# The second list of expert tiles in falling order, turned in blocks of pair, pair, single

## The edit

The second list is processed in falling order (tile 61 first, tile 0 last), so that its wholly empty tiles come first; these now point to 128 different rows each. The marks move from the first tile of each expert to the last one, and empty tiles have none of their own. The list is worked in groups: three single tiles, eleven times pair, pair, single, then two pairs. DVE transposes the pairs (48 tiles, before 40), PE the singles (23 tiles with the first list's 9, before 31). The gathers have ten places in place of six, and the two shares of a pair are computed together. At the first tiles ACT's copies and squares have a new order, PE does one expert tile before the first shares' inversion and aligns the last eight tiles of tokens one expert tile earlier, and DVE lays the sets in two halves and computes the row numbers ahead of the owners.

```diff
     UX = 4
-    UZ = 6
-    UD = 6
-    HOMES = (4, 5, 3, 1, 2, 0)
-    PAIRED = [n for n in range(FA + 3, NSEQ - 1) if (n - FA) % 3 == 0]
-    TURNED = [n for n in range(NSEQ) if n not in PAIRED and n - 1 not in PAIRED]
+    UZ = 12
+    UD = 8
+    UT = 3
+    UG = 6
+    SIZES = [1] * 3 + [2, 2, 1] * 11 + [2, 2]
+    STARTS = [FA + sum(SIZES[:k]) for k in range(len(SIZES))]
+    GROUP = [k for k in range(len(SIZES)) for _ in range(SIZES[k])]
+    assert sum(SIZES) == JB
+    BLOCKS = [k for k in range(len(SIZES)) if SIZES[k] > 1]
+    TURNED = [n for n in range(NSEQ) if n < FA or SIZES[GROUP[n - FA]] == 1]
+    HOMES = [9, 10, 11] + [(4, 5, 6, 7, 8, 0, 1, 2, 3, 9)[j % 10] for j in range(JB - 3)]
+    DPLACE = []
+    for k in BLOCKS:
+        to = DPLACE[-1][1] if DPLACE else 0
+        to += -to % SIZES[k]
+        DPLACE.append((to % UD, to + SIZES[k]))
     UY = 8
...
+        xin_more = flat[:, NT // 2 * C - UX * RW:NT // 2 * C].rearrange("p (h c) -> p h c", c=RW)
+        xinT_more = x[:, 2 * GT:2 * GT + UT, :].rearrange("p h (c n) -> p h c n", c=CH)
+        blocksT = [x[:, GT:2 * GT, :], work]
...
         def home(n):
-            return n % UX if n < FA else HOMES[(n - FA) % UZ]
+            return n % UX if n < FA else HOMES[n - FA]
+
+        def tiles_in(n, k=1):
+            h = home(n)
+            return xin[:, h:h + k, :] if h < 2 * UX else xin_more[:, h - 2 * UX:h - 2 * UX + k, :]
+
+        def tenant(n):
+            before = [m for m in range(n) if home(m) == home(n)]
+            return before[-1] if before else None
 
         def landed(n):
-            return (s_xi[n % UX], 16 * (n // UX + 1)) if n < FA else (s_zi[(n - FA) % UZ], 16 * ((n - FA) // UZ + 1))
-
-        def pair_of(n):
-            return PAIRED.index(n if n in PAIRED else n - 1)
+            if n < FA:
+                return s_xi[n % UX], 16 * (n // UX + 1)
+            k = GROUP[n - FA]
+            return s_zi[k % UG], 16 * sum(SIZES[k % UG:k + 1:UG])
+
+        def block_of(n):
+            return BLOCKS.index(GROUP[n - FA])
+
+        def blockT(n):
+            to = DPLACE[block_of(n)][0] + n - STARTS[GROUP[n - FA]]
+            return blocksT[to // UX], to % UX
+
+        def xinT_of(n):
+            return xinT[:, n % UX] if n < FA else xinT_more[:, (TURNED.index(n) - FA) % UT]
 
         def tileT(n, c):
             if n in TURNED:
-                return xinT[:, n % UX, c, :]
-            return pairT[:, (2 * pair_of(n) + (n not in PAIRED)) % UD, c * P:(c + 1) * P]
+                return xinT_of(n)[:, c, :]
+            where, at = blockT(n)
+            return where[:, at, c * P:(c + 1) * P]
...
-        SQUARED = [[], [16, 17], [18, 19], [20, 21, 22, 23], [24, 25, 26, 27, 28, 29, 30, 31]]
-        ALIGNED = [[], [22, 23], [], [24, 25, 26, 27, 28, 29, 30, 31]]
+        EARLY_SQUARES, MORE_SQUARES, LATE_SQUARES = range(TB, TB + 4), range(TB + 4, TB + 6), range(TB + 6, NT)
+        ALIGNED = [[], [22, 23], [24, 25, 26, 27, 28, 29, 30, 31]]
         LATE = (4, 5, 2, 3, 4, 5, 4, 5, 6, 4, 5, 6, 4, 5, 6, 4)
...
+                if n >= FA:
+                    if GROUP[n - FA] >= UG and n in STARTS:
+                        pool.wait_ge(*landed(STARTS[GROUP[n - FA] - UG]))
+                    was = tenant(n)
+                    if was is not None:
+                        if was in TURNED:
+                            pool.wait_ge(s_yt, TURNED.index(was) + 1)
+                        else:
+                            pool.wait_ge(s_dt, block_of(was) + 1)
+                        if was >= FA:
+                            pool.wait_ge(s_scale, was - FA + 2)
...
-            AHEAD += [min(n + UZ, NSEQ) for n in range(FA, NSEQ + 1)]
+            AHEAD += [min(n + min(9, 6 + (n - FA) // 3), NSEQ) for n in range(FA, NSEQ + 1)]
...
                 v.tensor_tensor(place, upto, total, ALU.subtract).then_inc(s_gt, 1)
                 ln[0] += 1
+                first_shares()
...
-                lnk(v.tensor_tensor(crossing, crossing, lastt[0:1, :], ALU.add))
+                lnk(v.scalar_tensor_tensor(crossing, crossing, -1.0, lastt[0:1, :], ALU.add, ALU.add))
                 along = spread(tiles[0:1, 0:1], [[1, JB], [0, E]])
                 lnk(v.tensor_tensor(one, along, spread(crossing[:, 0:1], [[0, JB], [1, E]]), ALU.is_equal))
                 lnk(v.tensor_reduce(marks, one, AX.X, ALU.max))
-                lnk(v.tensor_tensor(one, along, spread(tbeg[0:1, 0:1], [[0, JB], [1, E]]), ALU.is_equal))
+                lnk(v.tensor_tensor(one, along, spread(lastt[0:1, 0:1], [[0, JB], [1, E]]), ALU.is_equal))
                 lnk(v.tensor_reduce(owner[0:1, :], one, AX.X, ALU.max))
                 lnk(v.tensor_tensor(marks, marks, owner[0:1, :], ALU.max))
-                lnk(v.scalar_tensor_tensor(marks, tiles[0:1, :], tend[0:1, E - 1:E], marks, ALU.is_ge, ALU.max))
-                v.tensor_scalar(flags, marks, 16.0, None, ALU.mult).then_inc(s_mark, 1)
+                v.tensor_scalar(flags[:, ::-1], marks, 16.0, None, ALU.mult).then_inc(s_mark, 1)
...
+                n, i0 = KB // 2, h * KB // 2
+                lnk(v.tensor_tensor(sets[:, i0:i0 + n, 0, :], spread(partf[:, 0, i0:i0 + 1], [[1, n], [0, JB]]),
+                                    spread(tiles[:, 0:1], [[0, n], [1, JB]]), ALU.is_equal))
+                v.tensor_tensor(sets[:, i0:i0 + n, 1, :], sets[:, i0:i0 + n, 0, :],
+                                spread(numbers[:, i0:i0 + 1], [[1, n], [0, JB]]), ALU.mult).then_inc(s_numl, 1)
...
-                lnk(v.tensor_scalar(padset[:, E, :], tiles[:, :], tend[:, E - 1:E], None, ALU.is_ge))
-                v.tensor_scalar(padset[:, :, :], padset[:, :, :], lane[:, 0:1], None, ALU.mult).then_inc(s_oneh, 1)
+                lnk(v.scalar_tensor_tensor(padset[:, E, :], tiles[:, :], tend[:, E - 1:E], strays[:, :], ALU.is_ge, ALU.mult))
+                v.tensor_scalar(padset[:, 0:E, :], padset[:, 0:E, :], lane[:, 0:1], None, ALU.mult).then_inc(s_oneh, 1)
...
-                ins = v.tensor_copy(rows_ids[:, FA:NSEQ], later)
+                ins = v.tensor_copy(rows_ids[:, FA:NSEQ], later[:, ::-1])
...
+            def turn_block(n, k):
+
+                d = block_of(n)
+                at = DPLACE[d][0]
                 v.wait_ge(*landed(n))
-                v.wait_ge(*landed(n + 1))
-                if d >= UD:
-                    v.wait_ge(s_y, PAIRED[(d - UD) // 2] + 2)
+                if at + k > UX:
+                    v.wait_ge(s_y, FA)
+                before = [m for m in range(FA, n) if m not in TURNED and at <= DPLACE[block_of(m)][0] + m - STARTS[GROUP[m - FA]] < at + k]
+                if before:
+                    v.wait_ge(s_y, before[-1] + 1)
+                where, to0 = blockT(n)
                 for a in range(P // NB):
                     for g in range(P // NB):
-                        got = xin[NB * g:NB * (g + 1), home(n):home(n) + 2, 0:C].rearrange("p t (q a i) -> p t q a i", q=CH, i=NB)
-                        to = pairT[NB * a:NB * (a + 1), d % UD:d % UD + 2, :].rearrange("p t (q n) -> p t q n", q=CH)
+                        got = tiles_in(n, k)[NB * g:NB * (g + 1), :, 0:C].rearrange("p t (q a i) -> p t q a i", q=CH, i=NB)
+                        to = where[NB * a:NB * (a + 1), to0:to0 + k, :].rearrange("p t (q n) -> p t q n", q=CH)
                         ins = v.transpose(to[:, :, :, NB * g:NB * (g + 1)], got[:, :, :, a, :])
                 ins.then_inc(s_dt, 1)
 
-            def tile_share(n):
+            def block_shares(n, k):
 
                 j = n - FA
                 v.wait_ge(*landed(n))
-                v.wait_ge(s_scale, n - FA + 1)
-                lnk(v.tensor_tensor(part_scale[:, :], xin[:, home(n), C + 1:C + 2], kinds[:, 1, j:j + 1], ALU.mult))
-                v.scalar_tensor_tensor(scale[:, n:n + 1], xin[:, home(n), C:C + 1], kinds[:, 0, j:j + 1], part_scale[:, :],
-                                       ALU.mult, ALU.add).then_inc(s_scale, 1)
+                v.wait_ge(s_scale, j + 1)
+                kind = kinds[:, :, j:j + k].rearrange("p s j -> p j s")
+                lnk(v.tensor_tensor(part_scale[:, 0:k, :], tiles_in(n, k)[:, :, C:RW], kind, ALU.mult))
+                v.tensor_reduce(scale[:, n:n + k], part_scale[:, 0:k, :], AX.X, ALU.add).then_inc(s_scale, k)
 
...
             lay_first_shares()
             for t in (20, 21):
                 add_context(t)
-            first_shares()
             place_choices()
             for t in range(22, NT):
                 add_context(t)
             pad_places()
             lay_lanes(0)
+            scales(1)
             lay_lanes(1)
-            scales(1)
-            lay_members()
             pairs_of(1)
-            lay_numbers()
+            lay_sets(0)
+            lay_sets(1)
             pads()
+            ids()
             own_tiles()
-            ids()
             mark_tiles()
-            for n in range(FA, NSEQ):
-                if n in PAIRED:
-                    turn_pair(n)
```

(69 more changed lines are left out.)

28 lines of the change are left out of this document (11 added, 17 removed).

## The program it belongs to

```python
# x (2, 2048, 512), ctx (2, 154, 512), gate_w (8, 512), expert_w (8, 512, 512), all float32
def align_one(small, large):           # small: 154 context rows, large: 2048 tokens
    D = pairwise_euclidean(small, large)
    R = dtw_cost(D)                    # R[i,j] = D[i,j] + min(R[i-1,j], R[i,j-1], R[i-1,j-1])
    i_idx, j_idx, valid = backtrack(R)
    return zeros((2048, 512)).at[j_idx].add(small[i_idx] * valid)

def moe(xf):                           # 4096 tokens
    w, sel = top_k(xf @ gate_w.T, 2)
    w_full = zeros((4096, 8)).at[arange(4096)[:, None], sel].add(softmax(w))
    return einsum('ne,ned->nd', w_full, einsum('nc,edc->ned', xf, expert_w))

x = x + tanh(g_xattn) * vmap(align_one)(ctx, layernorm(x))
x = x + tanh(g_ffn) * moe(layernorm(x))
```

## The kernel as it stood

| | before |
|---|---|
| median of 3 runs | 583.71 us (582.79 to 586.08) |
| the profiled execution's own time | 581.6 us |
| its span | 579.8 us |
| PE busy, share of the span | 438.0 us, 76% |
| DVE busy | 447.6 us, 77% |
| ACT busy | 244.0 us, 42% |
| POOL busy | 225.5 us, 39% |
| expert matmuls of all tiles but the last, PE busy | 140.3 + 115.7 us |
| last expert matmul ends | about 562 us |

### Profiler output for the unedited kernel

The page is one execution under the profiler, slowest core; times in us unless marked ns, Lnnn a source line. Parts: engine busy times, 40 slices in busy tenths (PEclk is TensorE's granted clock), DMA queues, the critical chain, the costliest instruction groups (busy, mean ns, idle before and its releaser), DMA issues. The chain is left out here.

```text
span 579.8 us, 8105 instructions
## 1 busy us (share of the span) xinstructions
PE 438.0 (76%) x1869; PEld 254.8 (44%) x1869; DVE 447.6 (77%) x1955; ACT 244.0 (42%) x468; POOL 225.5 (39%) x214
## 2 busy tenths in 40 slices
PE   7989745556442300596897899999999999999970
PEld 7989733334332300243443544444444444444440
DVE  6768889999998888589866959957886878686600
ACT  5538787774745600596257122222222222222220
POOL 5560222000000000002071777676886687767522
PEclk9999975667755565689799899999999999999995
DMA  8966244460009100565999977797997789779743
GB/s 285 346 197 203 84 99 118 122 181 9 1 8 375 54 1 1 210 230 184 326 269 281 250 172 143 136 162 137 163 168 128 133 170 161 137 130 163 103 56 36
DMA packets 61388, 88.88 MB, mean 153 GB/s; under 512 B 24934, under 2 KB 25190, under 8 KB 61182
## 3 DMA queue, kind: packets, MB, share of 16 engines
q0 software_dynamic: 16048, 37.31, 35.8%
q1 hardware_dynamic: 38701, 42.64, 22.5%
q10 hardware_dynamic: 6592, 8.42, 4.9%
HBM read 48.92 MB, written 39.43 MB: 152 GB/s over the span
## 5 line engine op out<-in xcount | busy, mean ns | idle before, releaser
L1359 DVE STREAM_TRANSPOSE tokens<-stage 32x256 f32<-32x256 f32 x320 | 139.4, 436 | 39.5 <-DMA stage<-x_rows,row_ids 35.4
L725 POOL DMA_INDIRECT stage<-x_rows,row_ids x71 | 69.9, 985 | 202.5 <-DVE row_ids L1203 177.5
L2031 PE MATMUL psum<-big,tokens 128*128 x312 | 140.3, 592 | 0.0
L2031 PE MATMUL psum<-big,work 128*128 x248 | 115.7, 611 | 4.3 <-ACT work L1676 4.3
L2031 PEld LDWEIGHTS psum<-big,tokens 128*128 128x128 f32 x312 | 57.8, 190 | 65.5 <-issue 65.5
L745 POOL DMA_INDIRECT out_dram<-prow,row_ids x34 | 61.2, 1801 | 36.7 <-SPq L573 14.8
L2031 PEld LDWEIGHTS psum<-big,work 128*128 128x128 f32 x248 | 47.8, 196 | 61.4 <-issue 61.4
L745 POOL DMA_INDIRECT out_dram<-tokens,row_ids x36 | 57.2, 1588 | 44.9 <-SPq L573 18.2
L1687 ACT ACTIVATE tokens<-psum,tile_shares 128x512 f32<-128x512 f32 x36 | 24.7, 686 | 98.8 <-PE psum L2031 44.2
L1687 ACT ACTIVATE prow<-psum,tile_shares 128x512 f32<-128x512 f32 x34 | 23.3, 687 | 86.2 <-PE psum L2031 64.6
L1805 PE MATMUL psum<-ident,stage 128*128 128x128 f32 x128 | 29.6, 422 | 34.9 <-ACT big L1572 20.1
(11 more groups left out here) (391 smaller groups left out, 698.9 us busy)
## 6 DMA issues: line engine op xcount, KB each, us to landing
tokens<-in_x_dram SPq DMA_DIRECT2D x16, 1024.0 KB, 11.9
stage<-in_L_ffn_expert_w_dram ACTq DMA_DIRECT2D x8, 1024.0 KB, 5.5
out_dram<-tokens SPq DMA_DIRECT2D x8, 1024.0 KB, 9.4
x_rows<-tokens SPq DMA_DIRECT2D x7, 1024.0 KB, 8.3
tokens<-dist_rows SPq DMA_DIRECT2D x52, 64.0 KB, 2.1
dist_rows<-work SPq DMA_DIRECT2D x16, 160.0 KB, 2.0
dist_rows<-prow SPq DMA_DIRECT2D x5, 256.0 KB, 10.2
stage<-x_rows,row_ids POOLq DMA_INDIRECT x71, 4.4
```

The lines of the kernel that those rows point to most:

```text
L725: pool.indirect_dma_start(out=xin[:, home(n), :], out_offset=None, in_=x1_d[0:T, :] if n < FA else x1_d[:, :], in_offset=bass.IndirectOffs ...
L1359: ins = v.transpose(to[:, :, :, NB * g:NB * (g + 1)], got[:, :, :, a, :])
L2031: ins = nc.tensor.matmul(psum[:, UP + n % UP, :], tileT(n, c), expT[:, bass.ds(own, 1), c, :].rearrange("p o d -> p (o d)"), start=(c == 0 ...
```

## A guess before measuring

Expert matmuls were taken to keep PE busy from about 290 to 562 us. Gains of 4.8 + 6 + 1.5 + 8.7 = 21 us, less 2 us, gave 583.7 - 19 = 565 us (range 558 to 573 us).

## Measured

The edit saved 2.6% of the run time.

| | before | after |
|---|---|---|
| median | 583.25 us (581.30 to 586.08, 4 runs) | 568.13 us (567.43 to 568.94, 4 runs) |
| ratio, 95% interval | | 0.974 (0.970 to 0.978) |
| span of the profiled execution | 579.8 us | 565.7 us |
| first expert matmul of the second list starts | 336.3 us | 329.4 us |
| last expert matmul ends | 562.0 us | 554.05 us |

The kernel became faster by 15.1 us, within the stated range and 3 us more than the predicted 565 us. (A fourth run of the kernel before moved its median from 583.71 to 583.25 us.) The two spans differ by 14.1 us: 6.9 us are won before the second list's first expert matmul, 1.07 us within the second list (225.71 us before, 224.64 us after, from its first expert matmul's start to the last one's end), and 6.1 us in the tail.

What follows compares the result with a forecast made beforehand.

Steps and rivals of the forecast that it cites:

- the three terms: Gains on PE's path or its tail: fewer tiles turned by PE, less PE idling around the hand-over, a shorter tail.
- tail: End of kernel: last adds unmarked, last issue follows the last product at about 563.0 in place of 571.8 us: 8.7 us.
- eight tiles fewer transposed by PE: Second list: DVE takes over eight tiles' transposes from PE, at 0.6 us a tile: 4.8 us.
- PE done earlier with the first tiles and the hand-over: Around the first list's end: 6 of 7.8 us of PE idling and slow clock back; first tiles 1 to 2 us.
- taken off for waits for gathers: Later gather waits: 2 us of gain lost, since DVE already waited 26.1 us and DMA is full at the hand-over.
- The rival, DVE falling behind, 588 us: Steady stretch: DVE late at gathers, PE waits some 2 us in each of 12 rounds, clock drops; chance of slower 0.03.

## Looking back

### Why the prediction was right

The direction, the three terms and the range held: 565 us were predicted, with 558 to 573 us, and 568.1 us were measured, a ratio of 0.974 (0.970 to 0.978). The main cause is two terms of about the same size. At the end of the kernel fewer adds are marked (a marked add is issued only when those before it have landed): with the rising order, its marks and the empty tiles' old rows put back the kernel took 574.9 us, 6.8 us more. And the second list's matmuls start 6.9 us earlier: with the old order of ACT's and PE's work at the first tiles put back the kernel took 574.8 us, 6.7 us more. Eight tiles given back to PE for transposing cost 1.4 us, less than the scatter of the runs.

These three add up to 14.9 us of the 15.1 us that the change brought, but so close a sum is luck. By the ratios to the kernel before they are 7.3, 7.3 and 2.2 us. And the kernel with the old first tiles started its second list 2.1 us later than even the kernel before, so its 6.7 us is an upper bound. The ten places for gathers, the shares computed for two tiles at once and DVE's new order were not tested by themselves.

In the traces the change is worth 14.1 us. In the prediction's terms:

| | predicted | in the traces |
|---|---|---|
| tail | 8.7 us | 6.1 us |
| eight tiles fewer transposed by PE | 4.8 us | 3.5 us |
| PE done earlier with the first tiles and the hand-over | 7.5 us | 10.8 us |
| taken off for waits for gathers | 2 us | 6.3 us |

The sum came near because the two terms that were too small, a gain and a loss, nearly cancel; that part of it is luck.

**The tail, predicted 8.7 us: the mechanism right, the size too large.** It was said that the last adds are no longer marked, so that the last one is issued 1 us behind the last product and 8.7 us earlier (8.8 us by its own two times). Without the falling order and its marks three waits of 4.1 to 4.6 us came back. The time from the last product to the end of the span fell from 17.8 to 11.65 us, 6.1 us. What was missed is the last mark that remains, expert 0's last tile five tiles before the end: its add waited 4.93 us, the adds behind it were issued only about every 2 us, and the last one came 3.1 us behind the last product. The last add's landing also took 0.6 us longer than before.

**The transposes, predicted 4.8 us: mis-sized.** The prediction took PE's busy time for four transposes, 0.60 us a tile. But each group's busy time runs into the next one's: after the change four transposes began at 335.29 us and the matmuls behind them at 335.73 us, 0.44 us later. With eight tiles given back to PE its second list took 3.5 us longer, 0.44 us a tile. The Trainium skill, "Perfetto Trace Analysis", says in its opening note that for judging how close a kernel is to roofline matmul busy time is a bad metric, because matmuls are pipelined; in this trace too the busy time, 0.60 us, is not what four transposes cost, 0.44 us. Of the 3.5 us only a part arrived in the time: with eight tiles given back the last product ended 4.1 us later, but the last add was issued only 2.45 us later, since before it had stood behind the chain of adds. With the last tile in one piece the same edit moved both by 4.7 us. The medians agree (1.4 and 3.3 us), but the ratios to the kernel before do not (2.2 and 1.4 us), so that this is supported and not shown.

**The hand-over, predicted 7.5 us with the first tiles: the reason right, the size too small.** The reason given, ACT's copy of a transposed tile standing behind squares and a root, holds: with the old order PE's wait of 4.3 us for that copy came back, and the kernel took 574.8 us. PE was done with the first list 10.8 us earlier (324.4 in place of 335.2 us). Of that 1.0 us was already there at 269 us, ahead of what the change reorders, and there the profiled runs of all changed kernels differ by 1.5 us among themselves.

**The deduction of 2 us for waits for gathers: the right thing at the wrong place, and too small.** In the steady stretch PE never waited, and DVE's waits for gathers became fewer. The whole loss lies at the second list's first gather, since PE now came to it before the rows did: 3.5 us of longer waiting (4.08 in place of 0.62 us), 0.4 us for slower transposes and 2.4 us for the first tile's matmuls, with the granted clock at 0.50 from 328 to 334 us. Those 2.4 us took most of the 3.5 us of the transposes: the second list as a whole became only 1.07 us shorter.

The wait comes from the 1 MB stores of tokens that run beside the gather: with all four held back until it had landed PE waited 0.9 us there, with two of them held back 2.3 us. Neither gain could be kept in full, since held-back stores met the next gathers (571.2 us with all four held back). Two other suspects fell: the last store of rows, put first, no longer held up the gather and PE still waited 4.5 us; and with 15 of 16 tiles' small stores of shares left out it still waited 4.1 us. Among these stores a gather took 5.3 to 7.8 us, in place of 3.4 us in the kernel before, and one issued at 320.3 us was there at 328.2 us, another, issued at 323.1 us, at 329.1 us. What in the stores sets the moment of its landing stays open. The Trainium skill, "DMA: Bandwidth & Descriptors", section "Queues, rings and completion order", says that each DMA engine takes turns between the queues it has work for. That fits a gather that is slowed and is there at 328.5 us, while the four stores, issued from 308.7 us on, took 21.8 us to land in the median, so that two of them at least were still under way at 330 us; no run here shows the turns themselves.

**The rival, DVE falling behind, 588 us: wrong here, but near.** DVE was busy 84% of the stretch from 400 to 450 us, near the estimate (87%), and PE never waited for it. With all but four of the second list's tiles turned by DVE it was busy 96%, PE waited at the pairs, and the kernel took 580.4 us.

No version tried is clearly better than the changed kernel. The last store of rows put ahead of the shares gave 566.0 us with a ratio to the kernel before of 0.973 (0.970 to 0.975); two of the four stores held back on top of it, with the last tile in one piece, 566.1 us and 0.970 (0.968 to 0.972). These intervals overlap with the change's own.

### What to carry to other kernels

Price what is taken from a pipelined engine by the spacing of starts with and without it, not by the sum of its busy times. Where a chain of ordered transfers ends the kernel, order the work so that the forced waits come early enough for the backlog behind the last of them to drain; five tiles were not enough here. Removing a wait ahead of a hand-over brings the engine earlier to the next thing that isn't ready: look up when that thing is ready before counting the gain, and count the slower clock behind the new wait as well.

### What the hardware showed that was not expected

- Two stores of 2,048 pieces of 8 bytes, 16 KB each, filled the DMA engines for some 5 us: 89 GB/s at a share of 1.13 from 310 to 315 us, against 352 GB/s at 1.06 with 128 pieces each. They cost no time that was seen here (568.10 against 568.13 us): without them the gather behind them went out 2.1 us earlier and was there only 0.4 us earlier.
- A gather of 128 rows was issued at 332.4 us and its transpose began at 335.8 us in the kernel before, 3.4 us with the stores done; 3.4 to 3.5 us in three kernels whose stores were held back or done; 5.3 to 7.8 us in the ten others, with 1 MB stores under way.
- Where PE waited 2.3 us or more for the first gather (2.3 to 6.8 us in eleven kernels), the first tile's matmuls behind it took 4.6 to 6.0 us in place of 3.44 us, for the clock; in the one kernel with a wait of 0.9 us they took 3.44 us. The loss did not follow the length of the wait: 1.5 us behind 6.8 us, 2.4 us behind 4.1 us. With the long wait the clock was at 0.50 from 330 to 332 us already, before PE went on at 332.1 us, so part of the slow time fell into the wait.
